# Softmax of an attention kernel: sixteen biased exponents per tile on ScalarE, copies of the transposed probabilities on VectorE

**Trace summary.** The page is one execution under the profiler, slowest core; times in us unless marked ns, Lnnn a source line. Parts: engine busy times, 40 slices in busy tenths (PEclk is TensorE's granted clock), DMA queues, the critical chain, the costliest instruction groups (busy, mean ns, idle before and its releaser), DMA issues.

```text
span 2087.4 us, 33114 instructions
## 1 busy us (share of the span) xinstructions
PE 1607.3 (77%) x10588; PEld 1486.3 (71%) x10588; DVE 1441.6 (69%) x2914; ACT 878.7 (42%) x1701; POOL 522.1 (25%) x596
## 2 busy tenths in 40 slices
PE   3886498988488788886755878885697289999993
PEld 3775488887477677774555878885586279998993
DVE  4875767775787466666357667674886569898984
ACT  2441366564234222212204555652242156766761
POOL 2421134343143000000001353441432103323221
PEclk8996699999699689997757999997798589999997
DMA  2001466664300200000015655653000256766654
GB/s 71 1 1 41 139 217 208 222 203 135 101 0 1 76 21 0 0 0 0 1 41 166 206 191 195 205 192 100 30 1 1 88 182 233 243 217 214 230 200 144
DMA packets 152995, 235.67 MB, mean 113 GB/s; under 512 B 18280, under 2 KB 120828, under 8 KB 152892
## 3 DMA queue, kind: packets, MB, share of 16 engines
q1 hardware_dynamic: 141660, 203.74, 29.7%
q0 software_dynamic: 11232, 30.69, 4.6%
HBM read 210.66 MB, written 23.72 MB: 112 GB/s over the span
## 4 chain that ended last, share of the span: by engine, by line
PE 48%; DVE 24%; issue 13%; POOL 5%; DMA 4%; ACT 4%; SPq 1%; DVEq 1%; POOLq 0%; ACTq 0%
PE psum L1378 9%; PE psum L1380 9%; PE psum L1379 8%; PE psum L1818 3%; DVE h_parts L1639 3%; DVE w_parts L1607 3%; PE psum L1819 3%; PE psum L1820 3%; PE psum L901 3%; POOL probs L486 2%; DVE h_parts L1634 2%; DVE x L1746 2%; PE psum L562 1%; PE psum L2028 1%; DMA arena<-xn_scratch,ids_now 1%
## 5 line engine op out<-in xcount | busy, mean ns | idle before, releaser
L1378 PE MATMUL psum<-xT_parts,w_parts 128*128 128x256 f32 x1024 | 311.1, 304 | 90.3 <-DVE xT_parts L1621 66.1
L1379 PE MATMUL psum<-xT_parts,w_parts 128*128 128x256 f32 x1024 | 305.9, 299 | 0.0
L1380 PE MATMUL psum<-xT_parts,w_parts 128*128 128x256 f32 x1024 | 305.2, 298 | 0.0
L1378 PEld LDWEIGHTS psum<-xT_parts,w_parts 128*128 128x128 f32 x1024 | 213.1, 208 | 99.5 <-issue 79.5
L1378 PE MATMUL psum<-w_parts,h_parts 128*128 128x256 f32 x936 | 272.3, 291 | 3.3 <-DVE w_parts L1615 3.3
L1607 DVE TENSOR_TENSOR w_parts<-arena,w_parts 128x512 fp32r<-128x512 f32 x368 | 236.8, 685 | 41.4 <-ACT w_parts L1490 41.3
L1380 PE MATMUL psum<-w_parts,h_parts 128*128 128x256 f32 x936 | 265.2, 283 | 0.0
L1379 PE MATMUL psum<-w_parts,h_parts 128*128 128x256 f32 x936 | 265.2, 283 | 0.0
L1490 ACT CAST w_parts<-arena 128x512 fp32r<-128x512 f32 x368 | 210.2, 624 | 112.0 <-DMA arena<-in_L_ffn_gate_w 39.2
L1501 ACT CAST w_parts<-arena 128x512 fp32r<-128x512 f32 x276 | 165.8, 625 | 134.4 <-PE psum L1380 105.5
L1379 PEld LDWEIGHTS psum<-xT_parts,w_parts 128*128 128x128 f32 x1024 | 213.8, 209 | 0.0
(11 more groups left out here) (343 smaller groups left out, 3551.4 us busy)
## 6 DMA issues: line engine op xcount, KB each, us to landing
arena<-in_L_ffn_w SPq DMA_DIRECT2D x92, 512.0 KB, 4.4
arena<-in_L_ffn_W SPq DMA_DIRECT2D x92, 512.0 KB, 4.2
arena<-in_L_ffn_gate_w SPq DMA_DIRECT2D x46, 512.0 KB, 3.7
arena<-in_L_ffn_up_w SPq DMA_DIRECT2D x46, 512.0 KB, 5.4
arena<-in_L_ffn_down_w SPq DMA_DIRECT2D x46, 512.0 KB, 5.3
y_back<-ys_scratch SPq DMA_DIRECT2D x48, 256.0 KB, 4.1
xn_scratch<-arena SPq DMA_DIRECT2D x3, 2048.0 KB, 7.6
arena<-in_L_ffn_b SPq DMA_DIRECT2D x23, 128.0 KB
```

Of the source, the lines that this page charges most:

```text
L1378: t_eng.matmul(o, ah, bh, start=first, stop=False)
L1379: t_eng.matmul(o, ah, bl, start=False, stop=False)
L1380: return t_eng.matmul(o, al, bh, start=False, stop=last)
```

**Starting point.**

| quantity | value |
|---|---|
| time, median of 3 (range) | 2094.14 us (2088.26 to 2095.89) |
| profiled execution, time / span | 2089.14 / 2087.4 us |
| busy share of the span: TensorE, VectorE, ScalarE, GpSimd | 77%, 69%, 42%, 25% |
| busy in 100 to 140 us (first attention): TensorE, VectorE, ScalarE, GpSimd | 36.75, 31.09, 16.36, 12.48 us |
| granted TensorE clock in 100 to 140 us | 1.00 |

**Computes.**

```python
q, k, v = split(x_normed @ Wq.T + bq), split(ctx @ Wk.T + bk), split(ctx @ Wv.T + bv)
scores = (einsum('bhqd,bhkd->bhqk', q, k) * tau + delta) / sqrt(16)   # 64 keys
p = softmax(scores, axis=-1)
x = x + einsum('bhqk,bhkd->bhqd', p, v) @ Wo.T + bo
```

**Patch.** Before, VectorE subtracted the maximum of each head and wrote the shifted scores, ScalarE did one exponent over 128x1024, VectorE summed it, and ScalarE copied the transposed probabilities. After, VectorE takes the negated maximum of each bank, ScalarE does sixteen exponents of 128x64 straight from PSUM, each with its column of negated maxima as bias and its sum collected by the same instruction, and VectorE inverts the sums and does the copies. The semaphores for scores, maxima and exponents count banks in place of tiles: the next tile's scores of a bank wait for that bank's exponents, where they waited for the subtraction. Exponents also wait for the inverse of the tile before the last.

```diff
@@ -377,7 +377,7 @@
         def attention(L, x_before, x_here=None, mixture=None):
             load, add, s_comb = mixture or (None, None, None)
 
-            LINKS = 4 + 2
+            LINKS = 4
             io_w = {k: io[f"L{L}_xcond_W{k}"] for k in "kvqo"}
 
             s_w = signal("attn_weights", 11 * 16)
@@ -394,9 +394,9 @@
             s_var, s_rstd, s_norm = signal("attn_variance", UNITS), signal("attn_rstd", UNITS), signal("attn_normed", TILES)
             s_xT_ps, s_xhi, s_xT = (signal(f"attn_xT_{k}", UNITS) for k in ("in_psum", "high", "split"))
             s_q_ps, s_qhi, s_q = (signal(f"attn_q_{k}", UNITS) for k in ("in_psum", "high", "split"))
-            s_sc, s_sub, s_exp = signal("attn_scores", TILES), signal("attn_shifted", TILES), signal("attn_exp", TILES)
+            s_sc, s_top, s_exp = (signal(f"attn_{k}", DC * TILES) for k in ("scores", "top", "exp"))
             s_pT_ps, s_pT = (signal(f"attn_pT_{k}", 2 * TILES) for k in ("in_psum", "in_sbuf"))
-            s_sum, s_inv = signal("attn_sums", TILES), signal("attn_inverse_sums", TILES)
+            s_inv = signal("attn_inverse_sums", TILES)
             s_prob = signal("attn_probs", TILES)
             s_pv = signal("attn_pv", UNITS)
             s_hhi, s_hT = signal("attn_heads_high", UNITS), signal("attn_heads_split", UNITS)
@@ -525,8 +525,8 @@
                                 t.wait_ge(*s_kbd(2 * DC))
                             else:
                                 t.wait_ge(*s_kbd_later(2 * DC * b))
-                    t.wait_ge(*s_sub(2 * u + n))
                     for c in range(DC):
+                        t.wait_ge(*s_exp(none_if_first(DC * (2 * u + n - 1) + c + 1)))
                         for za, zb in PASSES:
                             t.matmul(bank(c), qT[k % 2][za][:, c, n * P:(n + 1) * P],
                                      kbd[zb][:, c, bass.ds(b, 1), :].rearrange("p a n -> p (a n)"),
@@ -534,7 +534,7 @@
                         ins = t.matmul(bank(c), ones_full[:, 0:P],
                                        rows[:, 0:D].rearrange("p (b k) -> p b k", b=B)[:, bass.ds(b, 1), :]
                                        .to_broadcast([P, HPC, KEYS]), start=False, stop=True)
-                    ins.then_inc(s_sc.sem, 1)
+                        ins.then_inc(s_sc.sem, 1)
 
                 def transpose_probs(s, n):
                     tile = 2 * s + n
@@ -637,23 +637,20 @@
                             keys, at = slice(64 * half, 64 * half + 64), (2 * j + half) * DK
                             a.copy(to[keys, :, j, at:at + DK], of[keys, :, j, half, :]).then_inc(s_vbd.sem, 1)
 
-                def probs_out(s, k, n):
-                    p, tile = (k - 1) % 2, 2 * s + n
-                    if n == 0:
-                        a.wait_ge(*s_pv(none_if_first(s - 1)))
-                    for h in range(2):
-                        a.wait_ge(*s_pT_ps(2 * tile + h + 1))
-                        a.copy(pT[p][:, 4 * h:4 * h + 4, n * P:(n + 1) * P],
-                               bank(2 + h).rearrange("p (c q) -> p c q", c=4)).then_inc(s_pT.sem, 1)
-
                 def exp(u, n):
-                    a.wait_ge(*s_sub(2 * u + n + 1))
-                    a.activation(probs[n], probs[n], ACT.Exp).then_inc(s_exp.sem, 1)
+                    tile = 2 * u + n
+                    a.wait_ge(*s_pT_ps(none_if_first(2 * tile - 2)))
+                    a.wait_ge(*s_inv(none_if_first(tile - 1)))
+                    for c in range(DC):
+                        a.wait_ge(*s_top(DC * tile + c + 1))
+                        for h in range(HPC):
+                            at = c * HPC + h
+                            ins = a.activation(probs[n][:, at * KEYS:(at + 1) * KEYS], bank(c)[:, h * KEYS:(h + 1) * KEYS], ACT.Exp,
+                                               bias=top[n][:, at:at + 1], accum_out=total[n][:, at:at + 1])
+                        ins.then_inc(s_exp.sem, 1)
 
                 def step(i, k):
                     s = 2 * i + k - 1
-                    if has(s):
-                        probs_out(s, k, 0)
                     if has(s - 1):
                         u = s - 1
                         a.wait_ge(*s_pv(u + 1))
@@ -667,14 +664,12 @@
                             a.wait_ge(*s_high(8))
                             a.wait_ge(*s_low(7))
                         spread_values(i)
-                    if has(s):
-                        probs_out(s, k, 1)
                     if has(s + 1):
                         exp(s + 1, 0)
                     if has(s + 2):
                         u = s + 2
                         a.wait_ge(*s_q_ps(u + 1))
-                        a.wait_ge(*s_sc(none_if_first(2 * u - 2)))
+                        a.wait_ge(*s_sc(none_if_first(DC * (2 * u - 2))))
                         a.copy(flat(qT[(k - 1) % 2][0]), bank(5)).then_inc(s_qhi.sem, 1)
                     if has(s + 3):
                         u = s + 3
@@ -712,21 +707,26 @@
                 low(kt_low, kt, kt_high).then_inc(s_low.sem, 1)
                 v.wait_ge(*s_low(7))
 
-                def shift(s, k, n):
-                    tile = 2 * (s + 1) + n
-                    v.wait_ge(*s_sc(tile + 1))
-                    sc = bank(0, 2).rearrange("p (h k) -> p h k", k=KEYS)
-                    ch.link(v.reduce_max(top[n], sc, AX.X))
-                    v.wait_ge(*s_pT_ps(none_if_first(2 * tile - 2)))
-                    v.tensor_tensor(probs[n].rearrange("p (h k) -> p h k", k=KEYS), sc,
-                                    top[n].unsqueeze(2).to_broadcast([P, HEADS, KEYS]), ALU.subtract)\
-                        .then_inc(s_sub.sem, 1)
+                def peak(u, n):
+                    tile = 2 * u + n
+                    v.wait_ge(*s_exp(none_if_first(DC * (tile - 1))))
+                    for c in range(DC):
+                        v.wait_ge(*s_sc(DC * tile + c + 1))
+                        v.tensor_reduce(top[n][:, c * HPC:(c + 1) * HPC], bank(c).rearrange("p (h k) -> p h k", k=KEYS), AX.X, ALU.max,
+                                        negate=True).then_inc(s_top.sem, 1)
 
                 def invert(u, n):
-                    v.wait_ge(*s_exp(2 * u + n + 1))
-                    v.reduce_sum(total[n], probs[n].rearrange("p (h k) -> p h k", k=KEYS), AX.X).then_inc(s_sum.sem, 1)
-                    v.wait_ge(*s_sum(2 * u + n + 1))
+                    v.wait_ge(*s_exp(DC * (2 * u + n + 1)))
                     v.reciprocal(inverse[n], total[n]).then_inc(s_inv.sem, 1)
+
+                def probs_out(s, k, n):
+                    p, tile = (k - 1) % 2, 2 * s + n
+                    if n == 0:
+                        v.wait_ge(*s_pv(none_if_first(s - 1)))
+                    for h in range(2):
+                        v.wait_ge(*s_pT_ps(2 * tile + h + 1))
+                        v.tensor_copy(pT[p][:, 4 * h:4 * h + 4, n * P:(n + 1) * P],
+                                      bank(2 + h).rearrange("p (c q) -> p c q", c=4)).then_inc(s_pT.sem, 1)
 
                 def step(i, k):
                     nonlocal ch
@@ -738,6 +738,8 @@
                         v.wait_ge(*s_comb(ROWS * (s + 4 if s < 0 else UNITS)))
                     if has(s):
                         invert(s, 1)
+                    if has(s):
+                        probs_out(s, k, 0)
                     if has(s + 3):
                         u = s + 3
                         for n in range(2):
@@ -755,7 +757,7 @@
                         ch.wait()
                         v.tensor_scalar(var_eps[:, 0:2], moments[:, 0:2, 1], EPS, None, ALU.add).then_inc(s_var.sem, 1)
                     if has(s + 1):
-                        shift(s, k, 0)
+                        peak(s + 1, 0)
                     if has(s + 3):
                         u = s + 3
                         v.wait_ge(*s_rstd(u + 1))
@@ -768,10 +770,12 @@
                         for z in range(2):
                             for c in range(DC):
                                 spread_keys(v, z, c, 0).then_inc(s_kbd.sem, 1)
+                    if has(s):
+                        probs_out(s, k, 1)
                     if has(s + 1):
                         invert(s + 1, 0)
                     if has(s + 1):
-                        shift(s, k, 1)
+                        peak(s + 1, 1)
                     if has(s + 2):
                         u = s + 2
                         v.wait_ge(*s_qhi(u + 1))
@@ -790,7 +794,7 @@
                 def chain_before(s):
 
 
-                    return 4 * upto(s + 3) + 2 * upto(s + 1)
+                    return 4 * upto(s + 3)
 
                 def upto(n):
 
```

**Estimate beforehand.** ScalarE was to bound the attention loops: 13.1 us of exponents plus 6.6 us make a 19.7 us unit, 5.5 us above 14.2 us; 24 units add 132 us to 2094 us. Predicted 2225 us, range 2140 to 2310 us.

**Outcome.** Change in run time: +1.5%.

The changed kernel takes 2122.41 us (2119.93 to 2129.07), the kernel before 2093.22 us: a ratio of 1.0147, 95% interval 1.0117 to 1.0178 (the two medians alone give 1.0139). It is slower by about 29 us, clear of the noise but less than 2%, where 132 us were forecast. The profiled execution took 2119.93 us.

What follows compares the result with a forecast made beforehand.

Steps and rivals of the forecast that it cites:

- the engine and the structure: Attention loop: ScalarE sets the unit of two tiles, 13.1 us of exponents plus 6.6 us, about 19.7 us against 14.2 us.
- the two gaps: ScalarE between exponent groups: about 2.5 us copying and waiting for token transposes, then about 4.1 us while VectorE works.
- the price of one exponent: Softmax on ScalarE: each 64-column exponent with bias and collected sum costs 0.34 to 0.50 us, likeliest 0.41 us.
- way to no slower: Attention loop: exponents near 0.24 us, bias and sum hidden, unit 14.3 us, about 2090 us; same 0.05, faster 0.04.
- the prediction's own formula: Attention loops: 32 exponents plus 6.6 us make a unit; its growth over 14.2 us counts for 24 units.
- its lowest price: Softmax on ScalarE: at 0.34 us an exponent, the unit is 17.5 us and the kernel 2173 us.
- The rival: Attention loop, posed with the experiments: copies in VectorE's fixed order lengthen the unit, alone by 1.2 to 1.6 us; no chance given.

**Why the prediction had the sign right and the size wrong.**

The prediction said: ScalarE comes to set the attention loop; a unit of two tiles takes 32 exponents at about 0.41 us plus about 6.6 us in which ScalarE waits or copies; that is 5.5 us more than before, 24 times, so 2225 us. The kernel took 2122.41 us, 1.47% more than before (interval 1.17% to 1.78%): the forecast direction, but if less than 2% is called the same, the outcome is one that had been given a chance of 0.05.

**The cause.** The slowdown is the sixteen exponents of a tile, each followed by a read of its sum, on ScalarE: 4.65 us in place of one exponent of 1.06 us on ScalarE and, on VectorE, one sum of 1.22 us and one subtraction of 1.22 us. The unit of two tiles went from 14.2 to 15.76 us, and the three loops together grew by 33.9 us. With the sums (and so their reads) left out the kernel took 2063.5 us, at a unit of 13.57 us; with two exponents of 512 columns, no bias and no sum it took 2036.88 us, at a unit of 12.66 us. So the exponents' form turns a gain into the loss, and the reads of the sums are the larger part of it. Neither of these two kernels makes the sums in another way; what VectorE's 1.22 us a tile would cost beside biased exponents was not run.

Part of the loss came by way of TensorE's clock. In the third to the sixth unit of each loop, before, the clock stayed at the upper level; with the change, in seven of these twelve units three matmuls of the scores took 1.57 to 1.65 us in place of 0.96 to 0.98 us. These seven took 17.03 to 17.75 us, or 15.96 and 16.17 us where the unit is the sixth, against 15.75 to 15.84 us and 14.65 us for the other five. Added up, the lower level stands for some 10 to 11 of the loops' 33.9 us: an estimate from these units, since no run held the clock.

**Right: the engine and the structure.** In the changed kernel the chain of waits gives 64% of a stretch of the loop to ScalarE's exponents. A unit is 4.65 us of exponents, 2.40 us to the second group (99.69 to 102.09 us), 4.65 us again, and 4.05 us to the next unit (106.73 to 110.78 us). The prediction had put 2.5 and 4.1 us for the two gaps: 6.6 us against 6.45 us measured. The second figure is partly luck: the gap of 4.05 us also holds VectorE's statistics of later tokens, about 1.2 us of it (108.29 to 108.95 and 109.55 to 110.06 us), which the prediction did not name.

**Wrong: the price of one exponent.** The prediction took the mean duration of activations with a bias, 0.481 us at 256 columns and 0.385 us at 128, drew the line to 64 columns (0.34 us) and added for the sum. A duration is not a pace: ScalarE starts the next instruction before the record of the last ends. The trace before had the pace, in the timeline of four such activations of 128 columns:

```profile
1150.74 1.17 ACT L1538 ACTIVATE arena<-psum,arena 128x128 f32<-128x128 f32 x4
```

and of two of 256 columns:

```profile
1156.90 0.84 ACT L1538 ACTIVATE arena<-psum,arena 128x256 f32<-128x256 f32 x2 [3.77 <-PE psum L1380]
```

Four take 1.17 us; with 0.385 us for the last of them they start every (1.17 - 0.385) / 3 = 0.26 us. The two of 256 columns start 0.84 - 0.481 = 0.36 us apart. The line through these gives 0.21 us at 64 columns, and without sums 0.198 us was measured. The sum adds 0.093 us. So an exponent with its sum cost 0.291 us where the prediction had 0.34 to 0.50 us, likeliest 0.41 us: this is the step that failed. The prediction's way to no slower, about 0.24 us with bias and sum hidden, failed too, because the sum is not hidden.

At 0.291 us the prediction's own formula gives 32 x 0.291 + 6.6 = 15.9 us a unit and 24 x 1.7 = 41 us; the loops gave 33.9 us and the whole kernel about 29 us. That the two are this near is in part luck, by two errors that offset. The formula gives all 24 units the full growth, while the seventh unit of a loop, for one, grew only from 13.60 to 14.54 us; and it has no term for the clock. The range, 2140 to 2310 us, reached below the 2173 us of its lowest price, but its low end still asks for about 0.30 us an exponent by the same formula, so the range missed too.

The Trainium skill, page "ScalarE: Activation LUTs", section "What ACT_TABLE_LOAD costs", says that an activation with a bias from memory takes about 280 ns + 0.833 ns a column and that activations back to back overlap by about 93 ns. An estimate from these figures for 64 columns is 333 ns alone and 240 ns in a row. The trace of the changed kernel agrees in kind, with 0.31 us for the first of a group and starts closer together than the records are long. The pace of 0.198 us measured without sums is below the estimate, and the measurement decides.

**The rival fell: copies on VectorE.** With the copies moved to VectorE and the softmax left alone the kernel took 2084.46 us, 0.9952 of before (interval 0.9932 to 0.9972), in a unit of 14.38 us: VectorE did them in time that it had spent waiting for the heads and the exponents. In the changed kernel they do stand in the chain of waits, with 5.3% of it, about 0.8 us a unit; no run took them out of it with the exponents kept, other than back to ScalarE. With the exponents as changed and the copies back on ScalarE it took 2188.38 us, 66 us more than the change. So the two halves of the change depend on each other: the moved copies keep the exponents from standing behind TensorE's transposes, and without that move the exponents cost 96 us, a part of it, not separated, at the lower clock.

**Open.** Outside the three loops the two traces differ by -3.1 us in sum, with +4.2 us between two stages and -7.5 us at the end, in code that is the same. The stretch at the end took 496.3 us in the one trace of the kernel before and 486.7 to 490.2 us in the traces of the five other kernels; why is not known. Nor is it shown why the clock fell in some units and not in others: ahead of the scores TensorE had waited for the exponents in both, 1.17 us ahead of a long group and 1.17 us ahead of a short one.

**What to carry to other kernels.**

Price many small instructions by the distance of their starts in a timeline, never by mean durations: for sixteen in a row the difference was 0.60 us of records against a pace of 0.291 us. Before splitting one wide activation into one per group of columns, multiply the pace by the count and set it against what the wide one and its helpers cost on the path; here the split, with bias and sums collected, was dearer by 3.1 us a unit than two wide exponents with neither. Price the collected sums apart: without them the same sixteen exponents a tile ran at 0.198 us. Look also at TensorE's clock in the trace after a change that makes it wait, and compare units at the same level. Moving copies to an engine that waits in the same step cost next to nothing (14.38 us a unit against 14.2 us), and took them out of the way of the engine that had become the limit.

**What the runs showed of the hardware.**

Collecting a sum on ScalarE is an instruction of its own in the trace, a read of the accumulator: its record is 0.19 us at the start of a group and 0.30 us at its end, and it adds 0.093 us to each exponent's pace (0.291 us with it, 0.198 us without). Along a group the records of the activations also grow, from 0.30 to 0.40 us, while the pace stays the same.

TensorE's granted clock, 1.00 throughout 60 to 160 us before, is lower in parts of the slower loops. Windows of the changed kernel (us, each engine's busy time and count, then granted clock, DMA share, GB/s):

```profile
80.00:100.00 20.00, 17.76 (x90) 14.60 (x87) 11.72 (x28) 15.85 (x96) 4.50 (x3) 0.83 0.00 1
100.00:120.00 20.00, 17.46 (x112) 15.46 (x113) 13.06 (x30) 14.23 (x84) 6.41 (x4) 1.00 0.00 0
```

TensorE's timeline in the first of these windows (start us, us):

```profile
82.91 1.65 PE L531 MATMUL psum<-kbd,qT 128*128 x3 [0.29 <-ACT probs L648]
...
93.27 0.85 PE L531 MATMUL psum<-kbd,qT 128*128 x3
```

Three matmuls of the scores took 1.65 us and, 10 us later in the same loop, 0.85 us (0.96 us at the upper level where they, too, wait for the exponents): the lower and the upper of the two clock levels (1.2 and 2.4 GHz). In the same timeline TensorE had waited 1.82 us for the probabilities before the transposes at 79.35 us; the matmuls are long from 80.53 us to about 87 us and short from then on. The unit with this stretch took 17.03 us (83.22 to 100.25 us on GpSimd), one at the upper level 15.76 us, so in that unit the clock cost up to 1.3 us.
